# Order of two kinds of jobs at a shared step: attention before routing

## The diff under test

The table of the second attention, FFN_HOOKS, is the union of both tables. Where a step has jobs of both, the routing's came first; now the attention's do. The first attention, the experts and the steps of all jobs stay as they are.

```diff
-FFN_HOOKS = {at: ROUTE_HOOKS.get(at, []) + ATT_HOOKS.get(at, []) for at in sorted({*ATT_HOOKS, *ROUTE_HOOKS})}
+FFN_HOOKS = {at: ATT_HOOKS.get(at, []) + ROUTE_HOOKS.get(at, []) for at in sorted({*ATT_HOOKS, *ROUTE_HOOKS})}
```

## The program it belongs to

```python
x = x + attn(layernorm(x)); x = x + xattn(layernorm(x), ctx)   # two sublayers before
y = layernorm(x)
h = layernorm(y, ln1); y = y + attention(h)        # causal, 16 heads of 16
h = layernorm(y, ln2)
scores = h @ gate_w                                # 8 experts
topk_scores, topk_idx = top_k(scores, 2); probs = softmax(topk_scores)
out = sum over the 2 experts of probs * ((silu(h @ w1[e]) * (h @ w2[e])) @ w3[e])
return x + y + out
```

## The kernel as it stood

| | |
|---|---|
| median of 3 runs | 1610.51 us (1610.06 to 1611.7) |
| profiled execution, its own time | 1615.29 us, span 1613.6 us |
| second attention, stretches of 40 us from 820 to 1100 us | TensorE busy 37.34 to 38.93 us, VectorE 29.30 to 33.39 us |
| granted TensorE clock in these stretches | 1.00, in one 0.96 |
| second attention, 800 to 1150 us, routing active | TensorE's idle time put down to ffn_maxes 6.7 us, to ffn_max_parts 4.0 us |

### Profiler output for the unedited kernel

The page is one execution under the profiler, slowest core; times in us unless marked ns, Lnnn a source line. Parts: engine busy times, 40 slices in busy tenths (PEclk is TensorE's granted clock), DMA queues, the critical chain, the costliest instruction groups (busy, mean ns, idle before and its releaser), DMA issues. The chain is left out here.

```text
span 1613.6 us, 30463 instructions
## 1 busy us (share of the span) xinstructions
PE 1443.5 (89%) x9786; PEld 1005.9 (62%) x9787; DVE 926.1 (57%) x2169; ACT 794.3 (49%) x1625; POOL 667.0 (41%) x708
## 2 busy tenths in 40 slices
PE   3799999999959999779999999999728999999994
PEld 2455665556438888655655555565316888888883
DVE  3677667776627777557787777777332333333331
ACT  1266556665625555416566566556403444444441
POOL 4244444454212333345466665764321322333231
PEclk9899999999979999879999999999858999999997
DMA  7533333233122543533333443444582333333334
GB/s 136 154 92 95 98 101 102 80 96 100 42 76 92 167 162 116 174 100 118 98 116 119 130 127 107 130 133 163 202 294 44 50 52 50 53 50 52 50 53 121
DMA packets 175510, 173.32 MB, mean 107 GB/s; under 512 B 47777, under 2 KB 159777, under 8 KB 174241
## 3 DMA queue, kind: packets, MB, share of 16 engines
q1 hardware_dynamic: 151168, 133.09, 27.7%
q0 software_dynamic: 13296, 18.00, 6.8%
q10 hardware_dynamic: 10928, 20.73, 3.8%
HBM read 105.73 MB, written 70.20 MB: 109 GB/s over the span
## 5 line engine op out<-in xcount | busy, mean ns | idle before, releaser
L985 DVE TENSOR_REDUCE self_maxes<-self_row 128x1 f32<-128x384 f32 (+3 forms) x352 | 213.9, 637 | 97.1 <-PE self_row L501 95.7
L985 DVE TENSOR_REDUCE ffn_maxes<-ffn_row 128x1 f32<-128x384 f32 (+3 forms) x352 | 216.1, 635 | 88.0 <-PE ffn_row L501 86.9
L673 ACT ACTIVATE self_probs<-self_key 128x512 f32<-128x512 f32 (+1 forms) x352 | 185.6, 558 | 96.4 <-PE self_key L513 92.9
L673 ACT ACTIVATE ffn_probs<-ffn_key 128x512 f32<-128x512 f32 (+1 forms) x352 | 186.1, 558 | 94.2 <-PE ffn_key L513 90.8
L1675 POOL DMA_INDIRECT result_rows<-y_sb,expert_meta x71 | 114.9, 1618 | 278.2 <-DVE y_sb L1767 248.6
L1102 POOL TENSOR_SCALAR_AFFINE_SELECT self_probs<-self_probs 128x512 f32<-128x512 f32 x128 | 80.5, 635 | 162.2 <-ACT self_probs L673 162.1
L498 PE MATMUL self_row<-k_rows,self_q_rows 96*128 96x384 bf16 (+3 forms) x512 | 130.8, 308 | 17.1 <-DMA k_rows<-self_parts 12.9
L498 PE MATMUL ffn_row<-k_rows,ffn_q_rows 96*128 96x384 bf16 (+3 forms) x512 | 131.2, 308 | 15.7 <-DVE ffn_maxes L985 9.2
L1733 ACT ACTIVATE y_sb<-expert_ht 128x512 f32<-128x512 f32 x71 | 42.4, 597 | 203.1 <-PE expert_ht L1696 203.1
L1722 PE MATMUL expert_out<-x_sb,y_sb 128*128 x568 | 134.4, 379 | 0.8 <-ACT y_sb L1733 0.8
L513 PE MATMUL ffn_key<-ffn_q_rows,k_rows 98*128 98x256 bf16 (+3 forms) x512 | 127.6, 302 | 6.2 <-DMA ffn_q_rows<-ffn_max 4.6
(11 more groups left out here) (319 smaller groups left out, 3352.0 us busy)
## 6 DMA issues: line engine op xcount, KB each, us to landing
split_weights<-y_sb SPq DMA_DIRECT2D x64, 256.0 KB, 2.6
hidden_w<-split_weights ACTq DMA_DIRECT2D x8, 2048.0 KB
self_q_rows<-self_parts SPq DMA_DIRECT2D x192, 64.0 KB, 2.3
k_rows<-self_parts SPq DMA_DIRECT2D x192, 64.0 KB, 2.2
ffn_q_rows<-ffn_parts SPq DMA_DIRECT2D x192, 64.0 KB, 2.3
k_rows<-ffn_parts SPq DMA_DIRECT2D x192, 64.0 KB, 2.3
y_sb<-sorted_rows SPq DMA_DIRECT2D x71, 128.0 KB, 2.1
y_sb<-in_L_ffn_w_dram SPq DMA_DIRECT2D x32, 256.0 KB, 3.3
```

The lines of the kernel that those rows point to most:

```text
L673: act.activation(probs[g % 2][:, at:at + len(heads) * n], key_ps[(u + g) % 2][:, 0:len(heads) * n], ACT.Exp, scale=DK ** -0.5).then_inc(ex ...
L985: dve.tensor_reduce(maxes[g % 2][:, heads[0]:heads[-1] + 1, qt], row_ps[step % ROW_BANKS][:, 0:len(heads) * n].rearrange("p (h n) -> p h n ...
```

## Expected

TensorE was taken to set the pace in the second attention, busy 37 to 39 us of every 40. Of at most about 4 us, some 0.5 us was to remain, forecast 1610.0 us, range 1606.5 to 1612.5.

## On the chip

The kernel now needs 0.65% more time.

The changed kernel takes 1623.24 us (median of 11 runs, 1617.54 to 1629.65) against 1614.47 us of the kernel before in the same comparison. The ratio is 1.0065, with a 95% interval of 1.0045 to 1.0085: about 10.5 us slower, and at least 7.

The account below looks back on a forecast made before the run.

Parts of the forecast that it names:

- The only case for another outcome: Maxima come sooner if VectorE's backlog is shorter in other bodies; 4.0 us kept, about 1606 us; faster by over 0.2%: chance 0.2.
- VectorE's sum up to the next maxima: Second attention: VectorE works without a gap, so the next maximum, behind both jobs, doesn't come sooner; TensorE waits about 1.1 us there.
- one pair: rs2 and mx3, second attention: with the attention first mx3 starts 0.55 us sooner; at most about 4 us, 0.25%, in six bodies.
- some other pairs: mt0's transposes ahead of the gate's products, ht1 ahead of ratio, ut2 ahead of row_of: shorten chains that nothing waits for.
- the wait of 4.0 us: TensorE's wait for ffn_max_parts in six bodies; it moves to ffn_maxes, whose 6.7 us in 11 waits grow to about 10.
- 0.1 us a body gained: What is left of the mx3 gain after the wait moves to ffn_maxes: perhaps 0.1 us a body, 0.5 us in all.

## Afterwards

### Why the prediction was wrong

- **The outcome.** Forecast was no change, 1610.0 us within 1606.5 to 1612.5; measured was slower by 0.65% (ratio 1.0065, 1.0045 to 1.0085). The only case for another outcome that it argued was faster, at 1606 us; slower had a chance of 0.1 and no mechanism. About 4 us of the 13 us between forecast and measured time are not the change's: the kernel before took 1614.47 us in the comparison, and 1610.51 in the three runs that the forecast started from.

- **The main cause.** Two small jobs of the routing on VectorE, dense (one addition of 128x32 f32) and picked (two products of that shape), now stand behind the attention's statistics at their steps, (2,3) and (2,6). By that they start 0.66 us later relative to GpSimd and fall into its split of the query and key projections in bf16 parts, which held them: dense took 0.72 us instead of 0.18, picked 1.39 us instead of 0.35. What stood behind them on VectorE came late, and TensorE waited for it: 0.46 us for the PSUM bank that a later addition of the routing (base) frees, and 1.69 us instead of 0.88 for the row maxima. A body, the pass for one sequence, grew from 56.71 to 58.39 us where it has both the routing and the statistics, as four bodies do. With the routing put first again at these two steps, and all else changed, the kernel took 1615.29 us (1.0006, 0.9991 to 1.0021). With memsets that read nothing in the place of the split, and dense as one tensor_reduce, the changed order took 1610.87 us, a ratio of 1.0000 (0.9984 to 1.0015) to the kernel before; the old order with the same memsets had 0.9988 (0.9969 to 1.0007). The Trainium skill states this contention in "SBUF — State Buffer", section "Who interferes with whom", for VectorE instructions with two inputs in SBUF beside a GpSimd instruction that reads SBUF; the trace agrees: dense, picked and, with the memsets, dense beside the causal mask each ended 0.05 us after the GpSimd instruction that held them, and picked ran in 0.28 us beside a memset.

- **The step that failed: that VectorE's sum up to the next maxima "is the same in either order".** The prediction took an instruction's duration as its own, so that reordering could only move VectorE's work. Here a duration depends on what GpSimd does at that moment: VectorE's busy time in the whole execution rose from 926.1 to 936.2 us with the same instructions. The hold also was to be seen before the change: row_of, a cast of 128x8 numbers on VectorE, took 0.55 us in four bodies, ending in the one looked at 0.03 us after a GpSimd subtraction, and 0.16 us in another body.

- **The second step that failed: only one pair was priced.** The prediction said that TensorE visibly waits for the order of one pair alone, mx3 (the split of the row maxima in two parts) and rs2 (the aggregation of the routing's statistics), and named some other pairs as harmless; it doesn't name dense and picked, for which nothing waited before. That held only as long as they were short and early. With the steps of dense and picked alone turned round the kernel took 1616.09 us, ratio 1.0020 (1.0005 to 1.0035), with a new wait for base of 1.9 us in all.

- **What was right.** For mx3 ahead of rs2, the forecast was that the wait of 4.0 us would fall and come back at the row maxima, from 6.7 to about 10 us. With the two costly steps put back that is what stood there: 1.6 and 10.1 us. Only the rest was mis-sized: not 0.1 us a body gained but 0.27 us lost (57.0 against 56.71 us). Part of it is again a longer instruction: mx3's cast, with one operand in SBUF, took 0.34 us instead of 0.17 in the body looked at, and ended 0.03 us after GpSimd's mask.

- **How much is accounted for.** The hold explains 1.68 - 0.52 = 1.16 us of a body's growth, 4.6 us in four bodies: with the memsets and the other form of dense the changed order still stood 0.52 us over the old one (56.94, the mean of three bodies, against 56.42 us). The 56.42 us are one body's; at a mean clock of 0.97 the difference is 0.56 us (58.54 against 57.98). That rest is what the order costs without these holds, mx3's pair among it. Four bodies at 1.68 us make 6.7 us. The measured loss of about 10.5 us is larger, and the two costly steps alone (0.20%) and the other steps alone (0.06%) do not add up to the 0.65% either. In the profiled execution the other 4.0 us of the stretch lie in bodies whose mean clock was 0.97 in one kernel and 1.00 in the other. Whether the change makes such bodies more frequent isn't settled: the old order with the memsets had four of them in its profile and was no slower. An estimate from the times of the runs: within each of the two kernels 0.001 of an execution's mean clock goes with about 1.1 us, and the mean is 0.9518 over 11 runs of the changed kernel and 0.9532 over 35 runs of the kernel before in a later comparison, which makes 1.5 us. So some 2 us of the loss are not accounted for.

### What to carry to other kernels

Before reordering jobs on an in-order VectorE, look at what GpSimd does at the place where each job will land, not only at which waits end there: a small instruction with two operands from SBUF grew fourfold here beside a GpSimd that reads (0.18 to 0.72 us). Instructions of one line whose durations come in two sizes (0.16 and 0.55 us for the same cast) are the sign of it. The remedy that was measured is a tensor_reduce in place of the addition: the sum over the two choices took 0.20 us beside the split and 0.21 us beside the mask. That it reads one operand is not enough to explain this, as casts with one operand were held (0.55 us beside the split, 0.34 us beside the mask).

### What was not expected of the hardware

The cost of a hold is counted as busy time: dense took 0.72 us with no idle time shown before it, dense and picked don't appear in TensorE's list of waits, and only the waits further on show that something grew. GpSimd's memset of 128x512 bf16 took 0.53 us and its cast of the same shape 0.61 us; for VectorE's two-operand instructions beside them they differ: 0.28 us for both instructions of picked beside a memset, 1.39 us beside the subtraction and the cast. And a stretch at the mean clock of 0.97 cost about as much as the whole mechanism: 57.98 against 56.42 us for a body with the same instructions, in the old order with the memsets.
